# Interleaving the two halves of token merging across batches, with row sums of the ranking on ScalarE and a bias on VectorE

**Trace summary.** The page is one execution under the profiler, slowest core; times in us unless marked ns, Lnnn a source line. Parts: engine busy times, 40 slices in busy tenths (PEclk is TensorE's granted clock), DMA queues, the critical chain, the costliest instruction groups (busy, mean ns, idle before and its releaser), DMA issues. The chain is left out here.

```text
span 11957.0 us, 167569 instructions
## 1 busy us (share of the span) xinstructions
PE 8171.2 (68%) x45521; PEld 5352.0 (45%) x45521; DVE 9191.7 (77%) x26006; ACT 6947.3 (58%) x11527; POOL 2151.1 (18%) x1960
## 2 busy tenths in 40 slices
PE   5555477777486765667878687876667768343899
PEld 4555455555243433334444344443334434233787
DVE  8999644444898988999999899998889989644333
ACT  0000011221697976878999799997788979122222
POOL 2323211111000000000000000000000000277666
PEclk9999955555566655656666666665666656555555
DMA  3222100000000000000000000000000000243211
GB/s 91 73 68 72 33 19 20 20 19 21 14 16 16 17 12 14 13 16 17 17 17 18 14 15 18 18 18 14 13 14 17 18 12 16 43 96 79 55 54 40
DMA packets 669893, 352.03 MB, mean 29 GB/s; under 512 B 587281, under 2 KB 605680, under 8 KB 665056
## 3 DMA queue, kind: packets, MB, share of 16 engines
q1 hardware_dynamic: 607920, 242.84, 9.5%
q0 software_dynamic: 58624, 60.72, 2.0%
q10 hardware_dynamic: 2384, 37.11, 0.9%
HBM read 200.20 MB, written 147.72 MB: 29 GB/s over the span
## 5 line engine op out<-in xcount | busy, mean ns | idle before, releaser
L1049 PE MATMUL a_psT<-a_qt,a_kt 74*122 74x366 bf16 x3456 | 1554.8, 450 | 969.1 <-ACT a_pT L1130 632.0
L1138 ACT ACTIVATE a_junk<-a_s,a_aim 122x1097 bf16<-122x1097 f32 x1152 | 1378.9, 1208 | 721.3 <-DVE a_s L1281 721.3
L1214 DVE MAX8 a_near<-a_below 122x8 f32<-122x274 f32 (+1 forms) x4608 | 1699.2, 430 | 0.1
L1052 PEld LDWEIGHTS a_psT<-a_weigh,a_drops 122*122 122x122 bf16 x10368 | 1571.0, 190 | 192.0
L1207 DVE SCALAR_TENSOR_TENSOR a_below<-a_s,a_te,a_signs 122x1097 f32<-122x1097 f32 x1152 | 1546.4, 1352 | 129.2 <-remote 128.3
L1130 ACT ACTIVATE a_pT<-a_psT 122x732 f32<-122x732 f32 (+1 forms) x1920 | 1371.6, 715 | 455.4 <-PE a_psT L1052 447.9
L1052 PE MATMUL a_psT<-a_weigh,a_drops 122*122 122x122 bf16 x10368 | 1522.5, 273 | 0.0
L1138 ACT ACTIVATE a_signs<-a_s,a_te 122x1097 bf16<-122x1097 f32 x1152 | 1400.9, 1219 | 4.4 <-DVE a_te L1199 4.4
L1065 PE MATMUL a_psO<-a_pT,a_v 122*32 122x366 f32 x6912 | 1401.3, 698 | 0.0
L1138 ACT ACTIVATE a_junk<-a_s,a_te 122x1097 bf16<-122x1097 f32 x1152 | 1389.2, 1209 | 0.0
L1049 PEld LDWEIGHTS a_psT<-a_qt,a_kt 74*122 74x122 bf16 x3456 | 616.8, 178 | 1667.0 <-issue 1648.1
(11 more groups left out here) (356 smaller groups left out, 14795.9 us busy)
## 6 DMA issues: line engine op xcount, KB each, us to landing
xbuf<-r_blank ACTq DMA_DIRECT2D x16, 1990.6 KB
e_xg<-xbuf SPq DMA_DIRECT2D x56, 568.8 KB, 4.3
r_bc<-pr SPq DMA_DIRECT2D x16, 1372.0 KB, 7.4
a_k<-kT SPq DMA_DIRECT2D x384, 51.5 KB
a_q<-qT SPq DMA_DIRECT2D x384, 51.5 KB
a_kt<-kT SPq DMA_DIRECT2D x384, 51.5 KB
a_qt<-qT SPq DMA_DIRECT2D x384, 51.5 KB
r_xt<-in_x SPq DMA_DIRECT2D x16, 784.0 KB
```

Source lines behind the costliest of these rows:

```text
L1049: pe.matmul(out[:, x, 0:CW], kt[q][:, u * QP:(u + 1) * QP], qt[q][:, c * CW:(c + 1) * CW], start=True, stop=False)
L1052: mm = pe.matmul(out[:, x, t * QP:(t + 1) * QP], drops[:, c * CT + t, u * QP:(u + 1) * QP], weigh[:, :], start=False, stop=t == CT - 1)
L1138: act.activation(out[:, :], s_[:, t, :], ACT.Sign, bias=at[:, t:t + 1], scale=-1.0, accum_out=total[:, t:t + 1]).then_inc(counted[r], 1)
L1214: mx = dve.max(near[:, t, g, :], below[t % 3][:, EDGES[g]:EDGES[g + 1]])
```

**Timings so far.**

- time before, median of 3: 11960.32 us (11940.51 to 11967.36)
- the profiled execution: 11958.84 us, its span 11957.0 us
- PE busy: 8171.2 us (68%)
- PE weight load busy: 5352.0 us (45%)
- DVE busy: 9191.7 us (77%)
- ACT busy: 6947.3 us (58%)
- POOL busy: 2151.1 us (18%)

**Computes.**

```python
# per image of 16: N = 3136 tokens of C = 64 channels, f32
xf = layer_norm(x)
score = einsum('bc,bnc->bn', xf.mean(axis=1) @ W_gt, xf @ W_k) * SCALE
order = argsort(-softmax(score))                 # "rank"
x_res, k_res = xf[order[:1568]], kproj[order[:1568]]
metric = k_res / norm(k_res)                     # "merge", front half
sim = metric[0::2] @ metric[1::2].T              # 784 x 784
max_sim, dst_all = sim.max(-1), sim.argmax(-1)
src_rank = argsort(-max_sim)                     # 471 sources are merged, 313 are kept
seg_sum, counts = segment_sum(src[merged], dst)  # "merge", back half
x_merge = concat([src_unm, (dst + seg_sum) / (1 + counts)])   # 1097 tokens
qkv = x_merge @ W_qkv
# "attend": attention, each query over its top 137 of 1097 keys; result scattered back
x = x + (full + x_prune) @ W_proj + b_proj       # "project", with the routing of the experts
x = x + mixture_of_experts(layer_norm(x))        # "experts"
```

**Modification.** Rank: the compare of tiles 0 to 26 writes the marks without an accumulator; ScalarE copies the marks with its own accumulator to get the row sums. Token tiles and indices have four buffers instead of two, and the next batch's preparation is put at later tiles. Merge: the front half of batch b+1 is interleaved with the back half of batch b on every engine; PSUM tiles are shared out so that X and Y belong to the front half and Z and W to the back half; rows are loaded two batches ahead into two buffers; q, k and v use four PSUM banks in rotation. Project: VectorE adds the bias in place of GpSimd.

```diff
-BEHIND = [0, 1, 8, 10, 11, 12, 13, 14, 15, 16]
+BEHIND = [0, 5, 10, 12, 13, 14, 15, 16, 17, 18]
+LAPS = 4
@@ rank, scalar
+            def body(i, u, first, more):
...
+                for j in range(NT - 1):
+                    act.wait_ge(compared, (NT - 1) * b + j + 1)
+                    if j >= 2 or not first or u:
+                        act.wait_ge(row_counted, (NT - 1) * b + j - 1)
+                    act.activation(spill[(u + j) % 2][:, j * TP:N], greater[j % MARKS][:, j * TP:N], ACT.Copy,
+                                   accum_out=cnt[:, 1, j:j + 1]).then_inc(row_counted, 1)
+                    if more and j == BEHIND[0] + 1:
+                        square(b + 1)
+                    if more and j == BEHIND[1] + 1:
+                        deviate(b + 1)
@@ rank, vector
                     if j >= MARKS:
                         dve.wait_ge(added, (NT - 1) * b + j - MARKS + 1)
-
-                    more_ = dve.tensor_scalar(greater[j % MARKS][:, at:N], bc[:, at:N], rk[:, j:j + 1], None, ALU.is_gt,
-                                              ALU.add, accum_out=cnt[:, 1, j:j + 1])
+                        dve.wait_ge(row_counted, (NT - 1) * b + j - MARKS + 1)
+
                     if j < NT - 1:
-                        more_.then_inc(compared, 1)
+                        dve.tensor_scalar(greater[j % MARKS][:, at:N], bc[:, at:N], rk[:, j:j + 1], None,
+                                          ALU.is_gt).then_inc(compared, 1)
                     else:
-                        link.after(more_, 1)
+                        link.after(dve.tensor_scalar(greater[j % MARKS][:, at:N], bc[:, at:N], rk[:, j:j + 1], None, ALU.is_gt,
+                                                     ALU.add, accum_out=cnt[:, 1, j:j + 1]), 1)
@@ merge, tensor (new order; the functions hold the matmuls of before)
+            def step(i, u, first, ahead, loads):
+                b = 2 * i + u
+                if ahead:
+                    turn(b + 1, i + u, 1 - u)
+                segments(b, 0, 2)
+                if not first:
+                    guess(b - 1)
+                if ahead:
+                    keys(b + 1)
+                segments(b, 2, NS - 1)
+                if ahead:
+                    turn_metric(b + 1)
+                segments(b, NS - 1, NS)
+                if ahead:
+                    compare(b + 1)
+                turn_merged(b, first)
+                if ahead:
+                    turn_max(b + 1)
+                unmerge(b, u)
+                heads(b)
+                grams(b)
@@ merge, vector (new order)
+            def step(i, u, first, ahead, loads):
+                b = 2 * i + u
+                if ahead:
+                    unit(b + 1)
+                if not first:
+                    estimate(b - 1)
+                average(b, u)
+                if ahead:
+                    closest(b + 1)
+                    choose(b + 1, False)
+                set_apart(b)
...
@@ project, gpsimd
-            def bias(b):
-                u = b % 2
-                pool.wait_ge(x_in[u], 16 * (b // 2 + 1))
-                pool.tensor_tensor(xts[u][:, :, :], xts[u][:, :, :], bproj[:, :].unsqueeze(1).to_broadcast([TP, NT, C]),
-                                   ALU.add).then_inc(biased, 1)
...
@@ project, vector
+            def bias(b):
+                xt = xts[b % 2]
+                dve.wait_ge(x_in[b % 2], 16 * (b // 2 + 1))
+                dve.tensor_tensor(xt[:, :, :], xt[:, :, :], bproj[:, :].unsqueeze(1).to_broadcast([TP, NT, C]),
+                                  ALU.add).then_inc(biased, 1)
...
             for b in range(B):
                 if b + 1 < B:
                     normalise(b + 1)
                 choose(b)
                 seat(b)
+                if b + 2 < B:
+                    bias(b + 2)
```

More of the change, by code:

```diff
@@ L206, in rank @@
         xt, xc, sq = (sb(x, [TP, NT, C]) for x in ("r_xt", "r_xc", "r_sq"))
-        xls = [sb(f"r_xl{u}", [TP, NT, C + 1]) for u in range(2)]
+        xls = [sb(f"r_xl{u}", [TP, NT, C + 1]) for u in range(LAPS)]
         small = sb("r_small", [TP, 12, NT])
@@ L219, in rank @@
         rks = [sb(f"r_rk{u}", [TP, NT]) for u in range(2)]
-        idxs = [sb(f"r_idx{u}", [TP, NT], U32) for u in range(2)]
+        idxs = [sb(f"r_idx{u}", [TP, NT], U32) for u in range(LAPS)]
         minus = sb("r_minus", [TP, 1], BF16)
@@ L223, in rank @@
         blank = sb("r_blank", [TP, CLEAR, XW])
+        spill = [sb(f"r_spill{i}", [TP, N], BF16) for i in range(2)]
         pk = ps("r_pk", [TP, NT])
@@ L233, in rank @@
              "probbed", "prob_turned", "prob_out", "prob_stored", "prob_in", "indexed",
-             "compared", "added", "taken", "started", "blanked", "cleared"))
-        scattered, laid = ([sem(f"r_{x}{u}") for u in range(2)] for x in ("scattered", "laid"))
+             "compared", "added", "taken", "started", "blanked", "cleared", "row_counted"))
+        scattered, laid = ([sem(f"r_{x}{u}") for u in range(LAPS)] for x in ("scattered", "laid"))
+        k.used = (*scattered, *laid, x_in, centred, squared, varied, rooted, normed, summed, meaned, gated, gtb_made)
         block = ctx.enter_context(nc.Block())
         def batches(eng, body):
[L240 to L244, removed]
+            for u in range(LAPS):
+                body(0, u, True, True)
+            if B > 2 * LAPS:
+                with eng.Fori(1, B // LAPS - 1) as i:
+                    for u in range(LAPS):
                         body(i, u, False, True)
-            if B > 2:
-                for u in range(2):
-                    body(B // 2 - 1, u, False, u == 0)
+            for u in range(LAPS):
+                body(B // LAPS - 1, u, False, u < LAPS - 1)
         def tokens(b):
@@ L267, in body @@
                 row = d.pr[bass.ds(b * NT, NT), :].rearrange("(a j) p -> a (j p)", a=1)
-                sp.dma_start(bcs[u][:, :], row.partition_broadcast(TP)).then_inc(prob_in, 16)
+                sp.dma_start(bcs[u % 2][:, :], row.partition_broadcast(TP)).then_inc(prob_in, 16)
                 sp.dma_start(d.y[bass.ds(b * N, N), :].rearrange("(j p) c -> p j c", p=TP), xls[u][:, :, 0:C]).then_inc(laid[u], 16)
             batches(sp, body)
-            for u in range(2):
-                sp.wait_ge(laid[u], 16 * (B // 2))
+            for u in range(LAPS):
+                sp.wait_ge(laid[u], 16 * (B // LAPS))
         @block.scalar
@@ L281, in _, with square, deviate @@
                               blank[0:OP, :, :].rearrange("p r c -> p (r c)")[:, 0:wide * C]).then_inc(cleared, 16)
-            with act.Fori(0, B) as b:
+            def square(b):
                 act.wait_ge(centred, b + 1)
                 act.activation(sq[:, :, :], xc[:, :, :], ACT.Square).then_inc(squared, 1)
+            def deviate(b):
                 act.wait_ge(varied, b + 1)
                 act.activation(sd, ve, ACT.Sqrt).then_inc(rooted, 1)
+            def body(i, u, first, more):
+                b = LAPS * i + u
                 act.dma_start(d.xbuf[bass.ds(b * TP * CLEAR, TP * CLEAR), :].rearrange("(p r) c -> p (r c)", p=TP),
                               blank[:, :, :].rearrange("p r c -> p (r c)")).then_inc(cleared, 16)
+                for j in range(NT - 1):
[8 more added lines that the diff above has]
+                        deviate(b + 1)
+            square(0)
+            deviate(0)
+            batches(act, body)
             act.wait_ge(cleared, 16 * (B + 3))
@@ L364, in _ @@
             batches(pool, body)
-            for u in range(2):
-                pool.wait_ge(scattered[u], 16 * NT * (B // 2))
+            for u in range(LAPS):
+                pool.wait_ge(scattered[u], 16 * NT * (B // LAPS))
         @block.vector
@@ L462, in body @@
                     if more and j in BEHIND:
[L463 to L466, removed]
+                        v = (u + 1) % LAPS
+                        if j == BEHIND[2] and not (first and v):
+                            dve.wait_ge(scattered[v], 16 * NT * (i if v else i + 1))
+                            dve.wait_ge(laid[v], 16 * (i if v else i + 1))
+                        parts[BEHIND.index(j)](b + 1, v)
                 link.all()
@@ L513, in merge @@
         sb, ps, sem = tensors(nc, ctx)
-        sd = sb("m_sd", [TP, NS, 2 * C])
-        own = sb("m_own", [TP, NS, 2])
+        sds = [sb(f"m_sd{u}", [TP, NS, 2 * C]) for u in range(2)]
+        owns = [sb(f"m_own{u}", [TP, NS, 2]) for u in range(2)]
         src1 = sb("m_src1", [TP, NS, C + 1])
@@ L549, in merge, with batches, rows, maxima @@
              "xm_out", "qk_made", "qk_out", "tok_made", "tok_out", "stored", "gram", "bdiag",
-             "guessed", "varied", "devved", "free", "src_copied", "ready", "cut", "left", "own_in"))
+             "guessed", "varied", "devved", "free", "src_copied", "ready", "cut", "left"))
+        rows_in, own_in = ([sem(f"m_{x}{u}") for u in range(2)] for x in ("rows_in", "own_in"))
         STORES = 2 * PARTS + 1
```

(177 more changed lines are left out.)

144 lines of the change are left out of this document (71 added, 73 removed).

**Forecast.** The prediction took VectorE to set rank's pace, TensorE to become merge's limit once interleaved, and GpSimd's queue to hold up project. Rank -270, merge -370 and project -60 us sum to -700 us: 11260 us, within 11000 to 11550 us.

**After the run.** Faster: a run takes 4.8% less time than it did.

The changed kernel takes 11380.69 us (11330.38 to 11391.9), against 11950.42 us before over the same runs: a ratio of 0.9521, 95% interval 0.9499 to 0.9544. The profiled execution has a span of 11389.8 us, 567.2 us less than before.

A forecast was written before the change was run, and what follows sets the result against it.

The forecast's parts named there:

- merge term: Merge: interleaved, TensorE becomes the limit; 74 us a batch instead of 97, 23 x 16 = -370 us.
- three sizes: Predicted savings by stage: rank -270 us, merge -370 us, project -60 us.
- without an accumulator a compare costs 0.65 ns a column instead of 1.04, and ScalarE has room for the sums: Rank: 448 compares take about 550 us, 300 us less; ScalarE's copies take about 45 us a batch.
- reading of the old rate: Rank: VectorE's compare with row sums, 1893 ns at average width 1624, taken as some 1.04 ns a column.
- its 300 us: Rank: the 448 compares were to fall from 848.3 to about 550 us on VectorE.
- the forecast 30 us: Rank: given back for the score broadcast, asked for later in the batch, and for ScalarE's lag.
- I add 6 us of stalls: Merge: ranking the next batch's maxima is about as long as the matmuls beside it; 6 us added, 74 us a batch.
- as the forecast had allowed for: Merge: a clock rising as TensorE gets denser would give more than the -370 us; no size given.
- GpSimd's issuing was the limit: Project: GpSimd issues 28 transfers of 1.04 us and gaps; without the 4 us bias its queue is 63.5 us shorter.
- the bias would cost nothing on VectorE: Project: VectorE's extra 2 us a batch for the bias fall into its waits, within the -60 us.

**Why the prediction was right, and its merge term too large.**

The prediction was 700 us less, in a range down to 400; measured were 570. Direction and mechanisms held, and two of the three sizes were too large: merge by 125 us and project by 24, while rank gave 36 more than forecast, which hides part of the miss in the total.

The main cause of the gain is rank: 306 of the 567 us between the two traces. The step "without an accumulator a compare costs 0.65 ns a column instead of 1.04, and ScalarE has room for the sums" held: the compares fell from 1.04 to 0.52 ns a column, and ScalarE's sums took 48 us of a 64 us batch. With VectorE's accumulator alone put back, a rank batch took 80.3 us instead of 63.7, and the kernel 11649 us instead of 11381; the buffers and places that changed with it are worth the other 2.6 us a batch. The forecast's reading of the old rate was loose: 1893 ns over 1624 columns are 1.17 ns, and 1.04 is the slope between widths, with some 200 ns fixed beside it, though its 300 us don't hang on that. The new rate was better than forecast, 0.52 ns: the 0.65 was a line through two compares of another kind, and two points with different operands make no rate. The compares lost some 370 us (848 to 474, and 5 for the last tiles) instead of the forecast 300, but more than the forecast 30 us came back in VectorE's waits: above all for TensorE's small products (88 us over rank, 34 before), then for the broadcast of the scores (32, 9 before) and for ScalarE's sums (23, none before). As a wait of 32 us for token tiles fell away, 306 remained against 270 forecast.

The second cause is merge, forecast at -370 and measured at -245: a batch takes 79.3 us, not 74. The step that was mis-sized is "I add 6 us of stalls". TensorE's own work was even less than forecast (61.5 us a batch instead of 68, at a granted clock of 0.61 instead of 0.55), but it stood still for 18 us. The clock did rise, as the forecast had allowed for, and the busy time shrank in the same proportion. The forecast compared the durations of engines as if they ran side by side undisturbed. GpSimd's splitting of q and k, 15 us a batch, had run while VectorE was idle; interleaved, it runs beside the ranking of the next batch's maxima, and VectorE instructions of 0.2 to 0.3 us then last until the GpSimd operation ends, 11.5 us in the batch read. With that splitting delayed only past the ranking, a batch took 73.9 us, and the stall fell on the index arithmetic. With it delayed past the ranking, the index arithmetic and the Gram product, and nothing else changed, a batch took 70.2 us and the kernel 11244 us; with most of it left out a batch took 69.7 us, at a higher clock (0.64 instead of 0.60). So the missing 125 us of the merge term are the two engines' contention, placed on the chain; without it the stalls are 7 us a batch, near the 6 forecast, and merge is 1133 us long, 389 less than before.

The Trainium skill, in "SBUF — State Buffer", section "Who interferes with whom", says that VectorE and GpSimd share a pair of SBUF ports as an exclusive lock: a VectorE instruction in a two-port mode needs it, one with two SBUF inputs meets it where the GpSimd operation reads SBUF, and the tensor-scalar form that also writes out its accumulator does not enter a two-port mode. The traces agree: the two-input instruction that counts ties in that ranking rose from 0.33 to at most 3.43 us, while the accumulating compare of 560 columns beside it kept its 0.78 us; and in rank GpSimd's scattering instructions rose from 974 to 1505 ns once the compare had no accumulator.

Project was forecast at -60 and gave -36. GpSimd's issuing was the limit, as said, but only 13 of the 16 bias operations lay inside the stretch from the first to the last transfer (51.6 us of the 63.5), and the issuing itself grew by 14 us, from 1027 to 1058 ns over 448 instructions. The step that failed is that the bias would cost nothing on VectorE, as it would fall into that engine's waits: in 14 batches one scattering instruction ended with the bias on VectorE and took about 2 us instead of 0.94, 14.7 us in all. That is read from the trace of the changed kernel; no run moved the bias elsewhere.

The stretch between merge's end and project's first transfer, nearly all attend, is 17 us longer, with nothing changed in attend. In the three other changed kernels that feed it the same numbers it is 11 to 21 us longer too. Executions of the changed kernel alone differ by up to 62 us, so whether that is the code's place or chance stays open.

**What to carry to other kernels.**

An accumulator output can cost the instruction half its rate: look whether an idle engine can sum. Before two stages are interleaved, list which engine pairs will run at once that did not before, not only each engine's busy time: a gap of VectorE may be what lets GpSimd run for nothing. When GpSimd must run, place it where the VectorE work beside it has slack; here a single added wait was worth 136 us. The same holds the other way round: work moved to VectorE can hold up GpSimd's issuing, as the bias did.

**What the runs showed of the hardware.**

VectorE's compare from f32 to bf16 runs at 0.52 ns a column without an accumulator and 1.05 with one, in two programs that differ only in where the rows are summed. A VectorE instruction of 7 columns took 4.19 us beside a GpSimd subtraction of 2196, and the stall falls on whichever two-input or accumulator-free tensor-scalar instruction meets GpSimd's: with GpSimd moved it went from the tie count to the index arithmetic (0.23 to 4.39 us). It goes both ways: a VectorE addition of 1792 columns with two inputs in SBUF, 2.02 us long, held a scattering instruction of GpSimd to 1.98 us instead of 0.94. In merge TensorE's busy time a batch went with the inverse of the granted clock, from 68.2 us at 0.55 to 60.0 at 0.64. On ScalarE the sum of a row costs a further 187 ns for reading its accumulator, 81 us over rank's 432 copies; of all of ScalarE's work there, 23 us showed up as waits of VectorE.
